# Loads, a position convolution and the zeroing of shared buffers placed among the making of ten maps

## The edit

SyncE loads the weights as soon as the two small maps are resized, and x of image 0 as soon as its buffer is zeroed, ahead of the stores of the maps. VectorE runs three taps of image 0's position convolution after each map from the second on. GpSimd zeroes x's padded buffer after the resize and, after the last map's store, the buffers qbd and fx; VectorE keeps the others, and "main_buffers_zeroed" counts to two. The constants' buffer csu moves behind the buffers of the resize, to addresses that the loads don't touch.

```diff
         tctx = ExitStack()
-        csu = sb("csu", [128, NCONST - nmain], c=tctx)
         src_s = [sb(f"src{s}", [128, (SH + 2) * SW], c=tctx) for s in range(2)]
         rows_s = sb("rows_s", [128, H, SW + 2], c=tctx)
         prod_s = sb("prod_s", [128, H * SW], c=tctx)
+        csu = sb("csu", [128, NCONST - nmain], c=tctx)
...
 (SyncE; the block of map_store and its ten calls moves from ahead of "loads" to behind load_x(0))
+            sp.wait_ge(s_rz, 1)
             loads = [
...
             for dst, src in loads:
                 sp.dma_start(dst, src).then_inc(s_w, 16)
...
+            sp.wait_ge(s_xz, 1)
+            load_x(0)
...
             def x_slot(i, n, shift):
-                if n == 0 and i == 0:
-                    load_x(0)
...
 (GpSimd)
-            pool.wait_ge(s_mz, 1)
+            pool.wait_ge(s_rz, 1)
+            pool.memset(xpad[:], 0.0)
+            pool.drain().then_inc(s_xz, 1)
+            for s in range(2):
+                pool.wait_ge(s_fup[s], 16 * ((NMAP + 1 - s) // 2))
+                pool.wait_ge(s_tst[s], 16 * ((NMAP + 1 - s) // 2))
+            pool.memset(qbd[:], 0.0)
+            pool.memset(fx[:], 0.0)
+            pool.drain().then_inc(s_mz, 1)
+            pool.wait_ge(s_mz, 2)
...
 (SyncE, TensorE and ScalarE wait for s_mz at 2, not 1)
...
 (VectorE, after the resize)
+            dve.drain().then_inc(s_rz, 1)
...
             for n in range(NMAP):
                 if n + 1 < NMAP:
                     map_image(n + 1)
                 map_copies(n)
+                if n == 0:
+                    dve.wait_ge(s_w, 16 * 13)
+                    dve.tensor_scalar(posw[:, 4:5], posw[:, 4:5], 1.0, None, ALU.add)
+                    dve.drain()
+                else:
+                    for j in range(3 * (n - 1), 3 * n):
+                        pos_taps(0, j)
             for s in range(2):
                 dve.wait_ge(s_fup[s], 16 * ((NMAP + 1 - s) // 2))
                 dve.wait_ge(s_tst[s], 16 * ((NMAP + 1 - s) // 2))
-            dve.wait_ge(s_w, 16 * 13)
-            dve.memset(xpad[:], 0.0)
-            dve.memset(qbd[:], 0.0)
             dve.memset(ofp[:], 0.0)
-            dve.memset(fx[:], 0.0)
             dve.memset(hats[:], 0.0)
             for n in range(2):
                 dve.memset(hb[n][:], 0.0)
-            dve.tensor_scalar(posw[:, 4:5], posw[:, 4:5], 1.0, None, ALU.add)
             dve.tensor_tensor(padd[:], padd[:], const("posadd"), ALU.add)
...
             def x_slot(i, n):
-                if isinstance(i, int) and i == 0 and n == 0:
-                    for j in range(27):
-                        if POS_AT[j] < NSL:
-                            pos_taps(i, j)
                 for j in range(27):
                     if POS_AT[j] == n:
                         pos_taps(after(i, 1), j)
-                    elif POS_AT[j] == n + NSL:
+                    elif POS_AT[j] == n + NSL and not (isinstance(i, int) and i == 0):
                         pos_taps(i, j)
```

More of the change, by code:

```diff
@@ L270, in build @@
         s_z = sem("setup_borders_zeroed")
+        s_rz = sem("small_maps_resized")
+        s_xz = sem("x_borders_zeroed")
         s_up = sem("feat_up_ready")
@@ L467, in _, with load_x @@
                              fst[0][0:NMAP].rearrange("p g r c -> p (g r c)")).then_inc(s_tz, 16)
+            def load_x(i):
+                sp.dma_start(xpad[:, 2:2 + H, 2:2 + W], a["x"][bass.ds(image(i), 1)].rearrange(
+                    "a p (h w) -> p (a h) w", w=W)).then_inc(s_xin, 16)
+            sp.wait_ge(s_rz, 1)
+            loads = [
+                (wqkv[:], a["qkv_w"]), (wo[:], a["wo_w"]), (w1[:], a["mlp_w1"]),
+                (w2[:], a["mlp_w2"].rearrange("(k p) o -> p k o", p=128)),
+                (wfsm[:], a["w_fsm_t"]), (watt[:], a["w_atten_t"]),
+                (woff[:], a["w_off_t"].rearrange("(k p) o -> p k o", p=128)),
+                (wom[:], a["w_om_t"]), (wdcn[:], a["w_dcn_t"]),
+                (posw[:], a["pos_w"]), (lepw[:], a["lepe_w"]), (cols[:, 0:15], a["cols"]),
+                (padd[:], a["b_om"].partition_broadcast(128)),
+            ]
+            for dst, src in loads:
+                sp.dma_start(dst, src).then_inc(s_w, 16)
+            sp.wait_ge(s_xz, 1)
+            load_x(0)
             def map_store(i, s, n):
@@ L481, in _ @@
                 sp.wait_ge(s_tst[s], 16 * ((NMAP + 1 - s) // 2))
[L482 to L496, removed]
             def qkv_stores(i, b):
@@ L653, in body @@
                             spread_columns(si, sg // NG, sg % NG)
-            sp.wait_ge(s_mz, 1)
+            sp.wait_ge(s_mz, 2)
             body(0, None)
@@ L1116, in body @@
                             x_rest(xi, n)
-            pe.wait_ge(s_mz, 1)
+            pe.wait_ge(s_mz, 2)
             pe.wait_ge(s_setup, 2)
@@ L1162, in _ @@
             act.drain().then_inc(s_setup, 1)
-            act.wait_ge(s_mz, 1)
+            act.wait_ge(s_mz, 2)
             act.wait_ge(s_setup, 2)
@@ L1447, in _, with pos_taps @@
                 dve.drain()
+            dve.drain().then_inc(s_rz, 1)
             wbat = const("wbat")
+            def pos_taps(i, n):
+                p, j = n // 9, n % 9
+                b0, b1 = PIECES[p]
+                prev = after(i, -1)
+                o = xw[:, b0 * BAND:b1 * BAND].rearrange("p (h w) -> p h w", w=W)
+                for k in (4, 0, 1, 2, 3, 5, 6, 7, 8)[j:j + 1]:
+                    y, x = k // 3, k % 3
+                    v = xpad[:, 1 + y + b0 * WS:1 + y + b1 * WS, 1 + x:1 + x + W]
+                    if k == 4:
+                        dve.wait_ge(s_xin, cnt(i, 16, 16))
+                        wait(dve, s_p5, cnt(prev, NB, b1))
+                        wait(dve, s_xst, cnt(i, 16 * NB, 0))
+                        last = dve.tensor_scalar(o, v, posw[:, 4:5], col(POSB), ALU.mult, ALU.add)
+                    else:
+                        dve.drain()
+                        last = dve.scalar_tensor_tensor(out=o, in0=v, scalar=posw[:, k:k + 1], in1=o,
+                                                        op0=ALU.mult, op1=ALU.add)
+                if j == 8:
+                    last.then_inc(s_pos, 1)
             def map_image(n):
@@ L1492, in _ @@
             dve.wait_ge(s_setup, 2)
[L1494 to L1513, removed]
             def qkv(i, b, k):
```

## What the kernel has to compute

```python
x = x + _dwconv(x, pos_w, pos_b)                  # 3x3, one filter per channel
y = _ln(xh, ln1_g, ln1_b)
qkv = y @ qkv_w + qkv_b                           # 49 windows of 8x8; each attends to its top 4 windows
...
xh = xh + (o + lepe) @ wo_w + wo_b
xh = xh + gelu(_ln(xh) @ mlp_w1 + mlp_b1) @ mlp_w2 + mlp_b2

feat_up = jax.image.resize(feat_s, (B, C, H, W), method='bilinear')   # 2 maps become 16, 64x64 becomes 56x56
...
feat_align = relu(_deform_conv(feat_up, offset_feat, w_offmask, b_offmask, w_dcn, b_dcn))
return feat_align + feat_l
```

## Where the time went without the edit

| what | us |
|---|---|
| median of three runs | 12361.66 |
| the profiled execution, its own time | 12376.14 |
| its span | 12374.3 |
| VectorE starts mixing the first map | 80.64 |
| last store of a map issued | 235.20 |
| first weight load issued | 248.78 |
| first zeroing of the main buffers | 260.97 |
| load of x issued | 286.31 |
| first tap of the position convolution | 297.07 |
| TensorE's first matmul on image 0 | 307.78 |

### One profiled run, no edit

How to read it: one execution, slowest core, us unless ns; L and a number is a source line. 1 busy time by engine, 2 the same in 40 slices (tenths; PEclk the granted TensorE clock), 3 DMA queues, 4 the chain that set the end, 5 groups by cost and what they waited for, 6 DMA issues and landing times.

```text
span 12374.3 us, 500766 instructions
## 1 busy us (share of the span) xinstructions
PE 10314.9 (83%) x187900; PEld 7790.5 (63%) x187900; DVE 7811.7 (63%) x11604; ACT 8581.8 (69%) x19604; POOL 6688.8 (54%) x6048
## 2 busy tenths in 40 slices
PE   3678888888888888888888888888888888882888
PEld 2346666666666666666666666666666666661667
DVE  6556657576666756666675766667576666751754
ACT  1357777777777777777777777777777777771777
POOL 0025555656555565655556565565656556566578
PEclk8789999999999999999999999999999999995999
DMA  4234444444444444444444444444444444441444
GB/s 137 57 84 118 115 113 120 116 117 116 115 118 114 118 112 118 117 116 117 116 112 119 118 115 117 116 119 114 118 118 116 115 119 115 116 115 39 113 124 116
DMA packets 1841852, 1394.44 MB, mean 113 GB/s; under 512 B 1036640, under 2 KB 1828960, under 8 KB 1836960
## 3 DMA queue, kind: packets, MB, share of 16 engines
q1 hardware_dynamic: 1834468, 1356.64, 43.1%
q0 software_dynamic: 4608, 2.37, 0.1%
HBM read 1182.07 MB, written 176.18 MB: 110 GB/s over the span
## 4 chain that ended last, share of the span: by engine, by line
PE 47%; DVE 12%; issue 10%; ACT 9%; DVEq 8%; SPq 5%; POOLq 3%; POOL 2%; DMA 2%; ACTq 1%
PE windows L1045 11%; PE bank_small L1003 7%; DVE bank_post L1560 6%; PE bank_small L1059 5%; DVEq L1559 5%; PE windows L1020 4%; PE bank_scores L920 3%; DVE prod L1616 3%; ACT hats L1263 2%; DVEq L1545 2%; PE bank_scores L929 2%; SPq L540 2%; PE bank_post L970 2%; PE bank_post L974 2%; SPq L538 2%
## 5 line engine op out<-in xcount | busy, mean ns | idle before, releaser
L1616 DVE TENSOR_TENSOR prod<-windows,wy 128x640 f32<-128x640 f32 x4032 | 3288.1, 820 | 2760.0 <-PE windows L1020 2042.8
L700 POOL TENSOR_TENSOR prod<-prod 128x768 f32<-128x768 f32 x1344 | 2453.2, 1825 | 3675.1 <-DVE prod L1616 3672.7
L1045 PEld LDWEIGHTS windows<-fx,hats 64*56 64x56 f32 x129024 | 2592.9, 131 | 1460.0 <-issue 1367.9
L1045 PE MATMUL windows<-fx,hats 64*56 64x80 f32 x129024 | 3277.9, 241 | 204.8 <-ACT valt L1310 65.0
L1263 ACT ACTIVATE hats<-hats,cst 128x448 f32<-128x448 f32 x4032 | 2659.8, 660 | 318.3 <-DMA hats<-sample_columns 265.6
L1267 ACT ACTIVATE hats<-hats 128x448 f32<-128x448 f32 x4032 | 2294.2, 569 | 0.7
L1560 DVE SCALAR_TENSOR_TENSOR bank_post<-xpad,lepw,bank_post 128x448 f32<-128x448 f32 x2688 | 1849.8, 688 | 220.5 <-issue 1.3
L1003 PE MATMUL bank_small<-wom,ofp 128*128 128x216 f32 x8064 | 1751.1, 354 | 84.6 <-ACT rt L1317 81.9
L702 POOL TENSOR_TENSOR prod<-prod 128x384 f32<-128x384 f32 x1344 | 1500.8, 1117 | 192.9 <-issue 1.4
L705 POOL TENSOR_TENSOR val<-prod 128x384 f32<-128x384 f32 x1344 | 1434.7, 1067 | 268.7 <-issue 235.0
L1003 PEld LDWEIGHTS bank_small<-wom,ofp 128*128 128x128 f32 x8064 | 1435.4, 194 | 141.1 <-issue 102.8
(11 more groups left out here) (197 smaller groups left out, 12041.0 us busy)
## 6 DMA issues: line engine op xcount, KB each, us to landing
hats<-sample_columns SPq DMA_DIRECT2D x2688, 294.0 KB
ksel<-k_windows SPq DMA_DIRECT2D x3136, 32.0 KB
vsel<-v_windows SPq DMA_DIRECT2D x3136, 32.0 KB
fx<-map_columns SPq DMA_DIRECT2D x64, 420.0 KB
xpad<-in_x SPq DMA_DIRECT2D x17, 1568.0 KB, 11.2
q_windows<-qb SPq DMA_DIRECT2D x112, 224.0 KB, 2.7
k_windows<-kb SPq DMA_DIRECT2D x112, 224.0 KB, 3.2
v_windows<-vb SPq DMA_DIRECT2D x112, 224.0 KB, 3.2
```

The source lines that it names most:

```text
L700: pool.tensor_tensor(v[:, :, 0:n], v[:, :, 0:n], v[:, :, n:2 * n], ALU.add)
L1045: last[h] = pe.matmul(o[XP * part:XP * part + W], hat[:, W * part:W * (part + 1)], fx[XP * h:XP * h + XP, g, row:row + WR, :].rearrange("p ...
L1616: dve.tensor_tensor(o, x, w.unsqueeze(3).to_broadcast([128, 2, CP * WR, CG]), ALU.mult).then_inc(s_wm, 1)
```

## A guess before measuring

The prediction took VectorE's chain up to image 0's first attention product to set the change: 54 us off, 37 us of taps added but 5 hidden, 5 us for stores and clock, 5 for GpSimd; gain about 12, so 12350 us, range 12334 to 12366.

## Timing with the edit

The kernel needs nearly the same time, 0.19% less.

The changed kernel takes 12344.53 us (median of 20 runs, 12317.91 to 12366.97), against 12367.02 us for 20 runs of the kernel before. The ratio is 0.9981, with a 95% interval of 0.9974 to 0.9988: between 15 and 32 us less. The profiled execution of the changed kernel has a span of 12358.2 us, in the upper half of its runs.

A forecast was written before the change was run, and what follows sets the result against it.

The forecast's parts named there:

- GpSimd's share: Zeroing at the start: 9,728 elements take GpSimd 8 to 23 us against 12 left to VectorE; 5 us charged.
- the landing of the last store: After the maps: last store issued at 235.2 us, landed by 248.8 before; the last three taps, 5 us, hide behind it.
- 54 us leave the chain behind the last store: Start of image 0: weights 12 us, zeroing about 13, x 11, first convolution piece 10.5, some 7 of the second go.
- The convolution's taps reappear in full while the maps are made: Map stage, paced by VectorE: 27 taps of 1.22 or 1.8 us lengthen it by 37 us; the last three, 5 us, hide.
- 5 us more for later stores and a sinking clock: Map stage: 5 us added for later map stores and for a TensorE clock that sinks in longer pauses.
- An earlier start is passed on to the end: Whole kernel: the time moves by whatever the first attention product of image 0 moves.

## Afterwards

### Why the prediction was right or wrong

The time fell by 22.5 us, interval 15 to 32, because the first normalised product of image 0 comes at 299.2 us in place of 318.9, 19.7 us earlier, and the main part passes an earlier start on to the end. Over eight variants of the kernel, 1 us of start was worth 0.9 us of time, give or take 0.2. In the two profiled executions 16.0 of the 19.7 us are still there at the first jump back of the main loop, and from there both take 10124 us. The predicted time of 12350 us and its range held the measured 12344.53, and the ratio of 0.9981 lies within 0.2%, though barely; the gain itself was forecast at 12 us, about half of what came. That the time was met more closely, within 5.5 us, is luck in part: the forecast started from 12361.66 us, a median of three runs that lies 5.4 us below that of 20. Two terms of the sum, GpSimd's share and the landing of the last store, account for the start's 19.7 us against 12; the others were off by 1 or 2 us each and cancelled.

- *54 us leave the chain behind the last store: weights, zeroing, x of image 0 and taps of its position convolution.* Right in sum: read step by step from the two traces it is 52 us (12 of weights, 14 of zeroing, 11 of x, 10.4 of the first piece of the convolution, 4.9 of the second in place of 7). As separate credits they mislead. With all but two of the weight loads put back behind the stores, the start was only 5.8 us later, because the loads then ran beside zeroing that still had to be done. The early load of x was not undone by itself.
- *The convolution's taps reappear in full while the maps are made, but for the last three: 32 us.* Right, at 31.1 us, and the main reason why the gain was 20 us and not 52. VectorE waits there only for single turned tiles, before and after (1.15 us before a copy), and these waits hid none of it. With the taps put back at the main start the last map's store was issued 31.1 us earlier and the first product came 12.0 us earlier. Moving the convolution was thus a loss of 12 us at the start, inside a change that gained; the gain comes from weights, x and zeroing. In the times this loss shows in one pair of kernels, which had short loop turns (28 us), and not in the other (4 us the other way).
- *5 us more for later stores and a sinking clock.* The stage of the maps grew by 35.0 us in all, 31.1 of it taps. The kernel with the taps put back started its maps 0.5 us later than the kernel before, so about 3.4 us are left. But 2.9 of these are neither stores nor clock: the first mixing instruction took 4.71 us beside GpSimd's 3.10 us of zeroing, and 1.85 us when VectorE zeroed that buffer itself. The granted clock of TensorE from 101 to 235 us did sink, from 0.82 to 0.77, but only some 0.5 us are left for it and for later stores together.
- *GpSimd's share of the zeroing may end last: 5 us charged.* This is the term that was mis-sized most. The bound came from GpSimd's additions, 2.4 ns per element; its zeroing took 6.72 us for 7,936 elements, 0.85 ns each, VectorE's own pace (6.67 us for the same buffer). It ended 3.8 us ahead of VectorE's setup and so cost nothing. With all zeroing on VectorE the start was 10.1 us later.
- *The landing of the last store was kept at its old length.* Missed in the same direction: 13.6 us before, 10.4 us after (issued at 270.18, GpSimd released at 280.62). With the taps put back it was 13.6 us again (239.04 to 252.69). The last two maps' stores are issued 15.1 us apart in the changed kernel and 9.9 us apart in the other two, so less is likely left in the queue ahead of the last one; that reason was not tested by itself.
- *An earlier start is passed on to the end.* The prediction took this for granted. It holds, by the slope over eight kernels and by the traces, but a second cause, as large as the change, can lie on top of a comparison. Three or four tiny fills ahead of VectorE's main loop took some 4.3 us off each of its 13 turns (9.4 or 9.7 to 5.2 us). The changed kernel became 23 us faster by them (18 us against its own runs of before) and the kernel before 29 us. The 13 turns add up to some 56 us, so part of it is lost again elsewhere, and where was not found. The change itself nearly left the turn alone: 9.67 us before and 9.44 after, at most 3 us in all, with 3788 and 3787 instructions up to the first jump back. So the measured 22.5 us come from the start and not from this.

The Trainium skill, in the page "Runtime: NRT & Kernel Launch", section "Instruction fetch mechanics", says that a taken branch to a page outside the two that are held forces a fetch before execution goes on. The traces agree in that the engine stands 7.79 us at the loop's turn with no semaphore named, and in that four instructions more ahead of the loop shorten the turn and save 13 packets of instructions, one for each turn (1214 in place of 1227). How long such a fetch holds the engine was not measured by itself.

The Trainium skill, in the page "GPSIMD Engine Reference", section "Specifications", has GpSimd share SBUF interfaces with VectorE, with contention for VectorE instructions in a two-port mode or with two SBUF inputs. The 4.71 us beside GpSimd agree, if that instruction, at 0.59 ns per element when alone, is in such a mode; VectorE's own zeroing beside GpSimd's kept its 3.15 us.

### What to carry to other kernels

Moving work into an earlier stage pays only where the engine that gets it waits there: first read whether its idle time is long enough and ends on something that the new work doesn't delay, and credit overlapping loads only with what sticks out beside the longest of them. Price an engine's instruction by a row of the same kind, since a fill and a two-input addition of the same engine differ almost threefold. When a change of 0.2% shifts instructions ahead of a loop, compare the loop's turn in both traces before putting the difference down to the change, and judge by several variants, because one pair of medians may show nothing of a difference of 12 us, or more than double it.

### What was not expected of the hardware

The turn of VectorE's loop depends on where the loop lies in its program: 9.4 to 9.7 us with 3787 or 3788 instructions up to the first jump back, 5.1 to 5.3 us with 3791, in four kernels of each kind. With the short turns 13 packets of instructions fewer were brought, one for each turn, and VectorE waited for TensorE's tile at every turn. A VectorE instruction with one SBUF input and one scalar took 2.9 us longer beside GpSimd's fill of another buffer, which lasted 3.10 us (4.71 us in place of 1.85); VectorE's fills lost nothing beside GpSimd's.
